# Five tiles instead of four brought back by products, and some instructions in another order

**Profile.** One profiled execution on the slowest core, in us unless ns is written; L12 is line 12 of the kernel. 1 busy time (PEld: TensorE's weight loads), 2 busy tenths in 40 slices (PEclk: granted clock), 3 DMA queues, 4 the chain that ended last, 5 costly groups with the idle time before them and its releaser, 6 DMA issues.

```text
span 131.7 us, 3695 instructions
## 1 busy us (share of the span) xinstructions
PE 122.6 (93%) x1063; PEld 86.5 (66%) x1063; DVE 98.9 (75%) x281; ACT 92.3 (70%) x394; POOL 89.1 (68%) x158
## 2 busy tenths in 40 slices
PE   5999999899999999999999899889899999999970
PEld 5978644455665666566557677577678877887960
DVE  4966588988799899797999668576947674889542
ACT  0150999999689899989799676566658785776510
POOL 6989799999986559985693158676654765665000
PEclk9999999999999999999999999999999999999999
DMA  2658989999999900011011221122633321151242
GB/s 53 188 159 231 303 170 307 255 320 303 303 308 303 306 7 0 5 40 40 25 61 43 65 66 61 40 64 61 165 107 86 100 67 38 45 165 43 53 151 80
DMA packets 14270, 17.09 MB, mean 130 GB/s; under 512 B 2085, under 2 KB 12969, under 8 KB 14154
## 3 DMA queue, kind: packets, MB, share of 16 engines
q1 hardware_dynamic: 11321, 14.06, 36.1%
q0 software_dynamic: 1504, 2.24, 6.9%
q10 hardware_dynamic: 1424, 0.56, 1.5%
HBM read 13.31 MB, written 9.85 MB: 176 GB/s over the span
## 4 chain that ended last, share of the span: by engine, by line
PE 59%; POOL 12%; DMA 11%; DVE 7%; issue 7%; ACT 2%; POOLq 0%; DVEq 0%; ACTq 0%; SPq 0%
PE ps_t L1494 12%; PE ps_s L1478 10%; PE ps_m L1512 7%; PE ps_t L1666 6%; DMA coef_rows<-in_condB_zR_dram 6%; POOL y_lines L712 4%; PE ps_s L1641 3%; PE ps_s L1474 3%; PE ps_s L1645 3%; PE ps_s L1642 3%; DMA w_nat<-y_lines 2%; DMA y_lines<-w_nat,x_tiles 2%; PE ps_s L1657 1%; POOL cols_in L551 1%; PE ps_t L1657 1%
## 5 line engine op out<-in xcount | busy, mean ns | idle before, releaser
L829 ACT ACTIVATE probs<-ps_s,neg_max 128x128 f32<-128x128 f32 x128 | 45.5, 407 | 3.3 <-DVE neg_max L975 3.0
L829 ACT ACTIVATION_READ_ACCUMULATOR probs<-ps_s,neg_max 128x1 f32 x128 | 31.7, 248 | 0.0
L712 POOL DMA_INDIRECT y_lines<-w_nat,x_tiles x21 | 20.6, 983 | 13.1 <-issue 7.1
L975 DVE TENSOR_REDUCE neg_max<-ps_s 128x4 f32<-128x512 f32 x32 | 20.8, 682 | 5.3 <-PE ps_s L1478 5.3
L705 POOL DMA_INDIRECT sorted_du<-pay,place_i x16 | 15.8, 986 | 6.4 <-issue 3.5
L1478 PE MATMUL ps_s<-k_slot,qT 32*128 32x512 f32 x64 | 18.0, 640 | 0.0
L1666 PEld LDWEIGHTS ps_t<-w_sb,hiddenT 128*128 128x128 f32 x100 | 13.5, 190 | 6.7 <-issue 5.0
L1494 PE MATMUL ps_t<-ident,probs 128*128 128x128 f32 x128 | 17.8, 279 | 0.0
L1666 PE MATMUL ps_t<-w_sb,hiddenT 128*128 (+1 forms) x100 | 16.7, 290 | 0.9 <-ACT hiddenT L886 0.5
L983 DVE COPY probsT<-ps_t 128x512 f32<-128x512 f32 x25 | 15.9, 665 | 0.7 <-PE ps_t L1494 0.6
L1494 PEld LDWEIGHTS ps_t<-ident,probs 128*128 128x128 f32 x128 | 13.9, 141 | 3.1 <-issue 2.5
(11 more groups left out here) (291 smaller groups left out, 255.9 us busy)
## 6 DMA issues: line engine op xcount, KB each, us to landing
sorted_du<-blank_rows SPq DMA_DIRECT2D x1, 5850.0 KB, 21.5
w_nat<-in_L_ffn_W_dram SPq DMA_DIRECT2D x2, 1024.0 KB, 8.7
x_tiles<-sorted_du SPq DMA_DIRECT2D x25, 65.0 KB, 1.9
w_nat<-y_lines SPq DMA_DIRECT2D x4, 256.0 KB, 3.0
x_nat<-in_x_dram SPq DMA_DIRECT2D x2, 256.0 KB, 3.4
y_lines<-x_tiles SPq DMA_DIRECT2D x1, 512.0 KB, 6.5
cond_w_sb<-in_L_cond_W_dram SPq DMA_DIRECT2D x6, 64.0 KB, 2.5
out_dram<-x_nat SPq DMA_DIRECT2D x3, 128.0 KB, 1.8
```

The lines of the kernel that those rows point to most:

```text
L712: pool.indirect_dma_start(out=y_lines, out_offset=bass.IndirectOffsetOnAxis(ap=x_tile(t)[:, D:D + 1].bitcast(I32), axis=0), in_=y_tile(t), ...
L829: last = nc.scalar.activation(probs[:, n % 3, i, :], ps_s[z][:, T * i:T * i + T], ACT.Exp, bias=neg_max[:, z, i:i + 1], accum_out=row_sum[ ...
L975: nc.vector.tensor_reduce(neg_max[:, n % 2, QC * i:QC * i + QC], s_bank(n, i).rearrange("i (c j) -> i c j", c=QC), AX, ALU.max, negate=True)\
```

**Starting point.**

- median of 3 runs: 133.32 us (133.18 to 133.36)
- profiled execution: 133.49 us, span 131.7 us
- TensorE (PE) busy: 122.6 us, 93%
- VectorE (DVE) busy: 98.9 us, 75%
- ScalarE (ACT) busy: 92.3 us, 70%
- GpSimd (POOL) busy: 89.1 us, 68%
- granted TensorE clock: 1.00 of full
- TensorE busy, 110 to 120.7 us: 10.70 us
- TensorE busy, 120.7 to 123.7 us: 3.00 us
- TensorE busy, 123.7 to 126.8 us: 3.10 us
- scatters to `y_lines`: 21, 20.6 us busy on GpSimd

**Task.**

```python
x = x + attention(cond(x, category))             # x: 8 x 128 tokens x 128
du = zX*lap_x(x) + zY*lap_y(x) + zR*x*(1 - x)    # 3-point Laplacians along both axes
top_vals, top_idx = top_k(du @ Wg, 2)            # Wg 128x8
weights = onehot(top_idx) * softmax(top_vals)
for e in range(8):
    u, v = du @ W1[e], du @ W2[e]                # 128x256 each
    out += ((silu(u) * v) @ W3[e]) * weights[..., e]
return x + out
```

**Patch.**

`BACK` goes from 4 to 5, so that tile 20 too is brought back by products, and 20 tiles are scattered instead of 21. Before, `x1 + line 0 + line 1 + products` was summed in that order for pair 2, and `x1 + products + line 0 + line 1` for pair 3; now both pairs add both lines first and the products' sums last. Beside that, instructions change their place: on ScalarE the second copy of the third unit's `du` (`repeat_du(2)`) goes ahead of the last copies of probabilities, and `copy_invT(4)` behind the gates; on TensorE `positions(2)` goes ahead of `transpose_inverses(4)`, `positions(4)` ahead of `expert_down(0)`, and four transposes of the identity (`keep_busy`) are taken out; on VectorE `gate_hidden(1)` goes ahead of `find_places(4)`.

```diff
-    BACK = 4
+    BACK = 5
...
             copy_duT(2)
+            repeat_du(2)
             copy_probsT_half(STEPS - 1, 0)
             copy_probsT_half(STEPS - 1, 1)
             spread_inverses(B - 1)
             first_residual(3)
-            copy_invT(4)
             tanh_gap(2)
             carry_gates(2)
-            repeat_du(2)
+            copy_invT(4)
             round_x(0)
...
-            def add_lines_first(p):
-
+            def add_both_lines(p):
                 b = 2 * (p % 2)
                 dve.wait_ge(line_in[p], 16)
                 nc.vector.tensor_tensor(partial[:, b:b + 2, :], x1[:, 2 * p:2 * p + 2, 1:D + 1],
...
                 dve.wait_ge(part_done, p + 1)
                 nc.vector.tensor_tensor(line[:, b:b + 2, 0, :], partial[:, b:b + 2, :],
                                         line[:, b:b + 2, 1, :], ALU.add).then_inc(both_done, 1)
-                dve.wait_ge(both_done, 1)
+
+            def add_last_tiles(p):
+                b = 2 * (p % 2)
+                dve.wait_ge(both_done, p - 1)
                 dve.wait_ge(back_done, p - 1)
                 nc.vector.tensor_tensor(result[:, 2 * p:2 * p + 2, :], line[:, b:b + 2, 0, :],
                                         back_bank(p)[:, 0:2 * D].rearrange("t (b d) -> t b d", b=2), ALU.add)\
                     .then_inc(res_done, 1)
-
-            def add_lines_last(p):
...
                 silu(t)
                 if t == FIRST:
                     rest_of_x(SECOND + 1)
+                gate_hidden(t)
                 if t == 1:
                     find_places(4)
-                gate_hidden(t)
...
-            add_lines_first(2)
-            add_lines_last(3)
+            add_both_lines(2)
+            add_both_lines(3)
+            add_last_tiles(2)
+            add_last_tiles(3)
...
             experts[0] = load_expert(0)
+            positions(2)
             transpose_inverses(4)
-            positions(2)
             weigh_values(STEPS - 1)
...
+                if t == 2:
+                    positions(4)
                 if t >= 2:
                     expert_down(t - 2, experts[t - 2])
...
-                if t == 2:
-                    positions(4)
-                    pe.wait_ge(x_lo, 3)
-                    keep_busy(4, x_bank)
                 if t - 1 < TILES:
                     turn_hidden(t - 1)
                 if t - 3 >= TILES - BACK:
                     bring_back(t - 3 - TILES + BACK)
```

**Forecast.** The prediction took TensorE to bound both changed places; transition 1.2 and 0.3 us plus tail 0.5 made 2.0 us, 0.1 off, giving 131.4 us, range 130.8 to 132.3.

**Effect.** Run time went down by 0.88%.

| | before | after |
|---|---|---|
| median of 22 executions each | 133.38 us | 132.16 us |
| range | 133.01 to 134.59 us | 131.81 to 141.89 us |
| ratio, 95% interval | | 0.9912 (0.9886 to 0.9938) |

The kernel became 0.9% faster, 1.22 us at the median. The forecast was 131.4 us in a range of 130.8 to 132.3; the way and the range hold, 0.14 us inside the upper bound, but of the 1.9 us forecast only two thirds came.

The account below looks back on a forecast made before the run.

Parts of the forecast that it names:

- the way: Direction of the whole kernel's time: faster, given a chance of 0.88.
- The transition's 1.2 us: Around hidden tile 1's turn: fillers of 0.66 us and TensorE's 0.53 us wait for VectorE both go, 1.2 us gained.
- It reached the end: After 99 us: GpSimd follows TensorE's tiles, so the gains of 1.2 and 0.3 us should reach the kernel's end.
- the chain of waits on TensorE from 96 us until the very end: Late kernel: waits run on TensorE from 96 us, passing only at the end to tile 20's scatter, line loads and additions.
- Positions(2) fills a stretch in which the chain waits 0.30 us for the spread inverses: On TensorE in the transition: positions(2) placed in that wait gains 0.3 us more.
- the tail: End of the kernel: one scatter fewer and lines added first; last addition ends near 128.9 instead of 129.42, 0.5 us gained.
- one scatter fewer lets the lines start 1.57 us earlier: In the tail: line loads start about 122.2 instead of 123.77 us and land near 125.2.
- The fifth tile's products: On TensorE in the tail: they cost 0.9 us without slack, so the products end at 128.4 us.
- The slow side that was feared: Without fillers the clock halves near 84 us for some 4 us, costing 3.5: 134.9 us; slower had chance 0.06.
- less 0.1: At the kernel's end: the two stores come nearer together, which may give back 0.1 us.

**Why the prediction was right, and where it was not.**

**The main cause of the measured gain is that TensorE no longer waits for VectorE at its turn of hidden tile 1: the turn comes 1.42 us earlier (10.05 us instead of 11.47 after a product that stands ahead of every changed place).** In the kernel before, TensorE made the last unit's positions behind a down product, VectorE then worked out the places from them, and only behind these made the product that writes the hidden tile. That tile was the last thing the turn waited for. Three things were changed on this chain, and the traces give each its size:

- TensorE makes the positions ahead of the down product. The kernel with all of the change but VectorE's old order still had its places 0.78 us earlier than the kernel before: 0.65 from this and 0.13 from the earlier `positions(2)`. No run has this move alone.
- VectorE writes the hidden tile ahead of the places. Putting only this order back moved the turn 0.64 us later, and the kernel took 132.94 us at full clock against 132.19.
- The four filler transposes are out. Putting only them back moved the turn 0.43 us later, and the kernel took 132.60 us.

0.13, 0.65 and 0.64 make 1.42 us; the fillers don't add to that. In the kernel before they ended at 84.64 + 0.66 = 85.30, while the hidden tile was written at 85.77: they ran in a wait and held nothing. Once the wait is gone they stand in the way, so that without taking them out 0.43 of the 1.42 us would be kept back.

**The transition's 1.2 us was right in sum, and its split was not.** The forecast added 0.66 us of fillers and 0.53 us of wait, which is the stretch of TensorE from the end of the positions to the turn, and both did go; 1.29 us was found beside the 0.13. But it priced the fillers by their duration: put back, they take 0.44 us of the stream.

**It reached the end, as forecast.** The last scatter that both kernels have starts 1.46 us earlier, counted from the same product. The kernel with the new orders and without fillers, but with the old tail, took 132.21 us, against 132.2 for the whole change. The forecast's picture of the way there was not what the profile has: it put the chain of waits on TensorE from 96 us until the very end, while in the kernel before that chain passes to ScalarE at 110.08 us and then runs along GpSimd's scatters to 120.73.

**"Positions(2) fills a stretch in which the chain waits 0.30 us for the spread inverses" was mis-sized.** From one product of weights and values to the next TensorE takes 1.65 us instead of 1.78: 0.13 us. The stretch is not filled. TensorE idled from 75.00 to 75.36 us ahead of the inverses' transpose, and in the first profile of the changed kernel it idles from 75.00 to 75.34 ahead of the positions that now stand there, so that the spread inverses were not all that it waited for. What it waits for, the profile doesn't settle: it puts the weight load there down to the chosen experts, which had been written at 74.78.

**The step that failed is the tail: "one scatter fewer lets the lines start 1.57 us earlier".** 0.5 us was forecast. The new tail alone, with orders and fillers as before, took 133.62 us against 133.32: nothing gained, a ratio of 1.0023 (0.9998 to 1.0048). The fifth tile's products cost what was forecast: they ended at 128.34 us. But the argument followed the wait that ended last, the scatter, and took it that without it the loads were free. A second condition stood only 0.4 us ahead of it. SyncE has the stores of pairs 0 and 1 ahead of the loads of pairs 2 and 3, the store of pair 1 waits for VectorE's additions of pair 1, and the buffer of pair 3's lines waits for them too. Those additions ended at 122.83 before, which would have let the loads start near 123.3, against 123.77. In the kernel with the new tail alone they end at 123.30, since VectorE makes a fifth 0/1 matrix (0.48 us) ahead of them, and store, load and load start at 123.31, 123.81 and 124.66. The new condition binds where the old one did.

**That the queue's order held back the tail's gain is shown by turning it round.** With both loads ahead of both stores the changed kernel took 131.47 us against 132.2, and the last addition ended 0.53 us after TensorE's last product instead of 0.95. The 0.42 us between them is nearly the forecast's 0.5. Only then does the last addition start with TensorE's last product (126.96 and 126.85 us); the profile's chain still runs through the load and VectorE, so that the two are about level. The 1.57 us did not come even then: counted from the same product, the first load starts 0.25 us earlier than the transition alone made it, because the last scatter is put down as landing after 4.30 us and not after the 2.96 that the forecast took from the scatter behind it.

**Forecast and found, in one line:** transition 1.2 and 0.3 forecast, 1.29 and 0.13 found; tail 0.5, less 0.1, forecast, and nothing found, or a loss of up to 0.3 us. 1.42 less 0.3 would be near the 1.22 us measured. That isn't settled: the kernel with the orders alone should then have gained 1.4 us and gained 1.16 at full clock (7 executions), and the trace of the kernel with the tail alone ends as late as before (55.08 and 55.06 us after the product from which the turn was counted). Executions of these kernels differ by up to 0.3 us ahead of the changed places. That the time fell in the range is in part luck: the tail, a quarter of the forecast, was wrong, and the range was wide enough to do without it.

**The slow side that was feared exists, but isn't the change's doing as far as the runs tell, and costs less.** The forecast feared that without the fillers TensorE's clock would fall to half near 84 us and cost 3.5 us. It did fall there in all three profiled executions with a mean clock of 0.987, all of them of kernels without fillers; the changed kernel had this mean clock, or 0.986, in 7 of 34 executions, and they took some 1.3 us more, not 3.5. The forecast's price was a slip: it let 3.5 us of work take twice as long, which needs 7 us at half clock; a stretch of 3.4 us at half clock loses 1.7 us of work at most. With the fillers back the mean clock still was 0.987 in 2 of 12. The kernel before showed 0.987 as well, in 5 of the 48 executions beside the experiments (134.60 to 135.24 us; two more, at 0.975 and 0.939, took 138.04 and 143.28). Whether 7 of 34 is truly more often than 5 of 48 stays open, and so does where in the kernel before its clock falls: no such execution of it was profiled.

**What to carry to other kernels.**

When a change takes away the wait that ended last, look for the condition that ends second on the same instruction, the order of its own queue included: a store that waits for a late addition holds every load behind it. Work added to an engine ahead of that addition (here a matrix of 0.48 us on VectorE) moves the whole row back. What is put back alone into the finished kernel doesn't add up to the gain: 0.43 and 0.64 us here are parts of 1.42 that overlap with a third, and the fillers that cost 0.43 after the change had cost nothing before it. And a short instruction chain that nobody is waiting for should stand behind the one product that another engine is idle for.

**What the runs showed of the hardware.**

TensorE's clock fell to half in a stretch ahead of which the engine was busy, not idle: 0.85 of the microsecond from 83 to 84 in the first profile, 0.75 in the execution of the very same kernel that kept the full clock, and 3.59 to 3.61 of the 4 us from 80 to 84 in all eight profiles, of which three show the fall. The same program's clock falls in some executions and not in others, and it costs 1.3 us of 132 when it does. The Trainium skill's page "TensorE: Matmul & The Clock Gate", section "What's actually happening", says that a gate passes half or all of the clock's pulses by how busy the engine has been lately; the two levels agree with the trace (0.50 and 1.00), but the busy shares read here don't tell the two kinds of execution apart.

A scatter of 128 rows was put down as landing 2.96 us after its start in the kernel before and 4.30 us after it in the kernel with the loads moved forward, while the windows show no bytes moved for the last two microseconds of that. Whether it is the scatter's completion that is late, or something that the profile doesn't name held the load, wasn't settled.
